# Mean layers with premultiplied aggregation weights and chunks of 3 and 4 blocks; experts' second layer by blocks of inner features

### Which function is being tuned?

```python
# N = 3125 nodes, 256 features, 53,125 directed edges (self loops among them)
x = x + _L0_gnn_ref(_layernorm(x), edge_index, ...)
x = x + _L0_ffn_ref(_layernorm(x)[None], ...)[0]        # 8 experts, top 1
x = x + _L1_gnn_ref(_layernorm(x), ...)                 # mean layers
x = x + _L1_ffn_ref(_layernorm(x)[None], ...)[0]        # gated networks

def _L0_ffn_ref(...):      # capacity C = 489 rows, D = 256, F = 1024
    hmid = relu(einsum('ecd,edf->ecf', buf, w1) + b1[:, None, :])
    ybuf = einsum('ecf,efd->ecd', hmid, w2) + b2[:, None, :]

def _L1_gnn_ref(...):
    h = x @ W_in + b_in
    deg = maximum(segment_sum(ones, dst), 1)[:, None]
    for l in range(3):
        agg = segment_sum(h[src], dst) / deg
        h = relu(agg @ W_agg[l] + h @ W_self[l] + b_hid[l])
    return h @ W_out + b_out
```

### What was edited?

Four things. (1) The mean layers use agg(h) @ W = agg(h @ W): each layer gathers rows that have been multiplied by its aggregation weights already. The products for the next layer (for the last layer: with W_out) are made from the feature-major h_t, which takes the place of the transposes and of the fp32 output product; DVE adds mean and own part. (2) All the mean layers' weights are loaded, bounded, scaled and split in the stage ahead, and the first layer's products are made there. (3) The chunks have 3, 4, 3, 4, 3, 4, 4 blocks, in the gated networks too; at a layer's end the next gather begins with the 21 blocks that are ready. (4) The experts' second layer runs f outside the three part products; two row blocks share a PSUM tile, and one DVE operation reads both.

```diff
 # experts, PE
-                        pe.wait_ge(s_hlo, C0 + KF * (e + 1))
                         for m in range(MT):
-                            pe.wait_ge(s_yo, C0 + MT * e + m - 1)
-                            for n, (a, b) in enumerate(PARTS):
-                                for f in range(KF):
-                                    mm = t_.matmul(py[m % 2][0:rows[m], :], hmp[:, a, f, m * P:m * P + rows[m]], w2p[:, k, b, f, :],
+                            if m % 2 == 0:
+                                pe.wait_ge(s_yo, C0 + MT * (e - 1) + m + 2)
+                            for f in range(KF):
+                                if m == 0:
+                                    pe.wait_ge(s_hlo, C0 + KF * e + f + 1)
+                                for n, (a, b) in enumerate(PARTS):
+                                    mm = t_.matmul(py[m // 2][0:rows[m], m % 2, :], hmp[:, a, f, m * P:m * P + rows[m]], w2p[:, k, b, f, :],
                                                    start=(n == 0 and f == 0), stop=(n == 2 and f == KF - 1))
...
 # chunks
+SIZES = [3, 4, 3, 4, 3, 4, 4]
+PERIOD = SIZES[0] + SIZES[1]
...
 # stage ahead, SP, DVE, ACT, PE
-                    sp.dma_start(dinv[:], bc(io["dinv_dram"], P, 0)).then_inc(s_dl, 16)
+                    for n, name in enumerate(("L1_gnn_W_agg", "L1_gnn_W_self")):
+                        for l in range(LAYERS):
+                            sp.dma_start(w_all[:, n * LAYERS + l], io[name][l].rearrange("(k p) f -> p k f", p=P)).then_inc(s_w32, 16)
...
-                        v.tensor_tensor(hn[:, u, :], pn[u % 2][:], b_in[:], ALU.add).then_inc(s_hn, 1)
...
+                    for i in range(1, 2 * LAYERS + 1):
+                        weights_lo(i)
...
+                    act.wait_ge(s_w32, 16 * (2 * LAYERS + 1))
+                    for i, (l, at) in enumerate(W_OF):
+                        if i >= 2:
+                            act.wait_ge(s_norm, W_OF[i - 2][0] + 1)
+                        nc.scalar.activation(w_abs[:, i % 2], w_all[:, at], ACT.Abs).then_inc(s_wabs, 1)
...
+                    for i in range(1, 2 * LAYERS + 1):
+                        weights_hi(i)
...
-                        for k in range(KD):
-                            mm = t_.matmul(pn[u % 2][:], norm.xt[:, u, k, :], w_in[:, k, :], start=(k == 0), stop=(k == KD - 1))
-                        mm.then_inc(s_pn, 1)
...
+                        for n, (a, b) in enumerate(PARTS):
+                            for k in range(KD):
+                                mm = t_.matmul(pn[u % 2][0:B, 0, :], h_t[:, a, k, bass.ds(t * B, B)], wp[:, 0, b, k, :],
+                                               start=(n == 0 and k == 0), stop=(n == 2 and k == KD - 1))
+                        mm.then_inc(s_pn, 1)
...
 # mean layers, PE
+                    def own(l, ch):
...
                         for m in range(KD):
                             ms = slice(m * P, (m + 1) * P)
                             for n, (a, b) in enumerate(PARTS):
                                 for k in range(KD):
-                                    t_.matmul(pw[m][:, 0:w], wp[:, l, 0, a, k, ms], aggp[:, ch.k, b, k, 0:w], start=(n == 0 and k == 0), stop=False)
-                                for k in range(KD):
-                                    mm = t_.matmul(pw[m][:, 0:w], wp[:, l, 1, a, k, ms], h_t[:, b, k, ch.nodes()], start=False,
-                                                   stop=(n == 2 and k == KD - 1))
-                            mm.then_inc(s_pw, 1)
...
+                                    mm = t_.matmul(pw[m][:, 0:w], wp[:, LAYERS + l, a, k, ms], h_t[:, b, k, ch.nodes()],
+                                                   start=(n == 0 and k == 0), stop=(n == 2 and k == KD - 1))
+                        mm.then_inc(s_ps, 1)
...
+                            for n, (x, y) in enumerate(PARTS):
+                                for k in range(KD):
+                                    mm = t_.matmul(pt[b // 2][:, b % 2, :], h_t[:, x, k, bass.ds((ch.b + b) * B, B)], wp[:, at, y, k, :],
+                                                   start=(n == 0 and k == 0), stop=(n == 2 and k == KD - 1))
...
+                            if pr is None and l:
+                                pe.wait_ge(s_lo, C0 + PAIRS * l - SIZES[-1] // 2)
+                                gather(l, ch, 0, every[:last], True, False)
+                                products(l - 1, Chunk(l - 1, NC - 1))
+                                pe.wait_ge(s_lo, C0 + PAIRS * l)
+                                gather(l, ch, 0, every[last:], False, True)
+                            else:
+                                gather(l, ch, 0, every, True, True)
+                            own(l, ch)
                             if pr is not None:
-                                turn(l, pr)
+                                products(l, pr)
+                            free(ch, 1)
+                            gather(l, ch, 1, every, True, True)
...
 # mean layers, DVE
+                                dve.wait_ge(s_ps, C0 + pr.g + 1)
+                                dve.wait_ge(s_agg, C0 + 2 * (pr.g + 1))
+                                for m in range(KD):
+                                    a = agg[:, pr.k, m, 0:w]
+                                    v.scalar_tensor_tensor(a, a, to_h[:, l:l + 1], pw[m][:, 0:w], ALU.mult, ALU.add).then_inc(s_z, 1)
+                                dve.wait_ge(s_thi, C0 + pr.g + 1)
+                                v.scalar_tensor_tensor(h_t[:, 1, :, pr.nodes()], hs[:, pr.k, :, 0:w], h_scale[:, l + 1:l + 2],
+                                                       h_t[:, 0, :, pr.nodes()], ALU.mult, ALU.subtract).then_inc(s_ht, 1)
...
```

More of the change, by code:

```diff
@@ L1211, in mixture @@
             ph = [s2.ps(f"phe{i}", [P, C]) for i in range(3)]
-            py = [s2.ps(f"pye{i}", [P, D]) for i in range(2)]
+            py = [s2.ps(f"pye{i}", [P, 2, D]) for i in range(2)]
             ptot = s2.ps("ptot_e", [P, 3])
@@ L1419, in step @@
                                 largest(e + 2, k, r + 1, m - 2)
-                            dve.wait_ge(s_mm2, C0 + MT * e + m + 1)
-                            v.scalar_tensor_tensor(yo[0:rows[m], m, :], py[m % 2][0:rows[m], :], inv_y[0:rows[m], k:k + 1],
+                            if m == 1:
+                                dve.wait_ge(s_mm2, C0 + MT * e + 2)
+                                v.scalar_tensor_tensor(yo[:, 0:2, :], py[0][:], inv_y[:, k:k + 1], bc(b2[:, e, :], 2, 1),
+                                                       ALU.mult, ALU.add).then_inc(s_yo, 2)
+                        dve.wait_ge(s_mm2, C0 + MT * (e + 1))
+                        for m in range(2, MT):
+                            v.scalar_tensor_tensor(yo[0:rows[m], m, :], py[1][0:rows[m], m - 2, :], inv_y[0:rows[m], k:k + 1],
                                                    b2[0:rows[m], e, :], ALU.mult, ALU.add).then_inc(s_yo, 1)
@@ L1447, in nodes @@
     def nodes(self):
-        return bass.ds(self.c * CN, self.nb * B)
-PAIRS = -(-NB // 2)
+        return bass.ds(self.b * B, self.nb * B)
+SIZES = [3, 4, 3, 4, 3, 4, 4]
+PERIOD = SIZES[0] + SIZES[1]
+PAIRS = sum(-(-n // 2) for n in SIZES)
+assert len(SIZES) == NC and sum(SIZES) == NB
 def layer(engine, l, step):
@@ L1476, in mean_network @@
     C0 = 4
+    WL = KD * D
     with Space(nc, outer) as s:
         h_t = s.sb("h_t", [P, 2, KD, N], F16)
-        parts = [s.sb(f"parts{i}", [B, 2, NB, D], F16) for i in range(2)]
-        dinv = s.sb("dinv_all", [P, N])
-        w_out = s.sb("w_out", [P, KD, D])
+        parts0 = s.sb("parts0", [B, 2, NB, D], F16)
+        wp = s.sb("wp", [P, 2 * LAYERS + 1, 2, KD, D], F16)
         bias = s.sb("bias", [P, KD * (LAYERS + 1)])
@@ L1500, in mean_network @@
             group = [slice(UN * g, UN * (g + 1)) for g in range(GROUPS)]
-            pn = [s1.ps(f"pn{i}", [B, D]) for i in range(2)]
+            pn = [s1.ps(f"pn{i}", [P, 2, D]) for i in range(2)]
             pf = [s1.ps(f"pf{i}", [P, KD, B]) for i in range(2)]
+            w_abs = s1.sb("w_abs", [P, 2, KD, D])
             w_sq = s1.sb("w_sq", [P, KD, D])
@@ L1543, in _ @@
                     v.tensor_copy(b_sum[:], pb_sum).then_inc(s_col, 1)
+                    for l in range(LAYERS + 1):
+                        dve.wait_ge(s_norm, 2 * (l // 2) + 2)
+                        v.tensor_reduce(w_bound[:, l:l + 1], norms[l], AX.X, ALU.max).then_inc(s_wb, 1)
+                    dve.wait_ge(s_wb, LAYERS + 1)
+                    n = float16_scale(nc, dve, s_wb, LAYERS + 1, w_scale[:], w_inv[:], w_bound[:])
                     dve.wait_ge(s_root, 1)
@@ L1547, in _ @@
                     dve.wait_ge(s_sc, 1)
-                    float16_scale(nc, dve, s_sc, 1, scale[:, 0, 0:1], scale[:, 0, 1:2], bound[:, 0:1])
-                    v.tensor_scalar(bias_s[:], bias[:, 0:KD], scale[:, 0, 0:1], None, ALU.mult).then_inc(s_sc, 1)
-                    dve.wait_ge(s_bin, 16)
+                    n = 1
```

(141 more changed lines are left out.)

175 lines of the change are left out of this document (57 added, 118 removed).

### What did one profiled run look like?

How to read it: one execution, slowest core, us unless ns; L and a number is a source line. 1 busy time by engine, 2 the same in 40 slices (tenths; PEclk the granted TensorE clock), 3 DMA queues, 4 the chain that set the end, 5 groups by cost and what they waited for, 6 DMA issues and landing times. The chain is left out here.

```text
span 1688.4 us, 26273 instructions
## 1 busy us (share of the span) xinstructions
PE 1358.4 (80%) x9391; PEld 958.6 (57%) x9391; DVE 863.2 (51%) x1594; ACT 746.0 (44%) x1133; POOL 163.5 (10%) x205
## 2 busy tenths in 40 slices
PE   2658885799997149889427599999999999987598
PEld 2438885799997126656326444454444445557265
DVE  8479983699983437776179322121121211226455
ACT  0539996678864045665237411111111200014476
POOL 1200000000002511001252400000000000002010
PEclk9968885899996569999659799999999999995799
DMA  7003446946400534240320474637461773501011
GB/s 194 14 1 119 137 134 147 150 89 130 84 2 1 175 105 149 80 142 24 76 70 0 112 149 97 126 60 158 99 144 25 151 145 74 93 2 35 7 37 40
DMA packets 131354, 150.94 MB, mean 89 GB/s; under 512 B 20004, under 2 KB 122704, under 8 KB 130510
## 3 DMA queue, kind: packets, MB, share of 16 engines
q1 hardware_dynamic: 122542, 139.14, 35.9%
q0 software_dynamic: 8736, 10.77, 2.3%
HBM read 115.94 MB, written 34.22 MB: 89 GB/s over the span
## 5 line engine op out<-in xcount | busy, mean ns | idle before, releaser
L1730 PE MATMUL pa<-a_chunk,parts 125*128 125x500 f16 (+1 forms) x2100 | 409.5, 355 | 11.0 <-issue 5.9
L1730 PEld LDWEIGHTS pa<-a_chunk,parts 125*128 125x128 f16 x2100 | 192.6, 98 | 221.2 <-issue 19.6
L1797 ACT ACTIVATE rows_all<-rows_all 128x500 f16<-128x500 f32 (+1 forms) x42 | 24.2, 575 | 395.2 <-DVE rows_all L1862 395.2
L1862 DVE TENSOR_TENSOR rows_all<-pa,dinv_all 128x500 f32<-128x500 f32 (+1 forms) x42 | 26.2, 623 | 336.8 <-PE pa L1730 336.8
L977 PE MATMUL acc<-h,e_hi 125*125 125x257 f16 x1250 | 145.6, 276 | 14.7 <-ACT e_hi L908 14.7
L977 PEld LDWEIGHTS acc<-h,e_hi 125*125 125x125 f16 x1250 | 140.7, 138 | 15.0 <-ACT e_hi L908 15.0
L707 ACT ACTIVATE ai<-count 125x500 f16<-125x500 f32 (+1 forms) x175 | 107.0, 760 | 26.2 <-PE count L748 25.5
L1317 PE MATMUL pye<-w2p,hmp 128*128 128x256 f16 (+1 forms) x768 | 95.2, 290 | 22.6 <-DVE hmp L1408 14.6
L900 ACT ACTIVATE et<-s_part,t_bias 125x500 f32<-125x500 f32 (+1 forms) x175 | 101.0, 653 | 16.0 <-DMA s_part<-s_dram 13.4
L1317 PEld LDWEIGHTS pye<-w2p,hmp 128*128 128x128 f16 (+1 forms) x768 | 81.1, 111 | 36.6 <-issue 22.2
L954 DVE SCALAR_TENSOR_TENSOR et<-et,a_chunk 125x2500 f32<-125x2500 f32 (+1 forms) x35 | 86.6, 2475 | 26.1 <-DMA a_chunk<-AT_dram 26.1
(11 more groups left out here) (426 smaller groups left out, 2232.3 us busy)
## 6 DMA issues: line engine op xcount, KB each, us to landing
a_chunk<-AT_dram SPq DMA_DIRECT2D x22, 2734.4 KB
AT_dram<-at SPq DMA_DIRECT2D x25, 683.6 KB
w<-in_L_ffn_w SPq DMA_DIRECT2D x16, 1024.0 KB, 8.7
a_chunk<-AT_dram SPq DMA_DIRECT2D x22, 317.4 KB
a_chunk<-AT_dram SPq DMA_DIRECT2D x2, 2050.8 KB
buf_dram<-zeros SPq DMA_DIRECT2D x4, 1024.0 KB, 15.0
xe<-buf_dram SPq DMA_DIRECT2D x8, 512.0 KB
ybuf_dram<-yo POOLq DMA_DIRECT2D x24, 128.0 KB, 2.0
```

Source lines behind the costliest of these rows:

```text
L1730: mm = t_.matmul(pa[ch.k][m][:, 0:ch.nb * B], parts[l % 2][:, q, j, m * P:(m + 1) * P], a_chunk[:, ch.k, j, 0:ch.nb * B], start=(q == 0 an ...
```

### What were the times without the change?

| | |
|---|---|
| median of 3 runs | 1695.18 us (1690.7 to 1697.58) |
| the profiled execution | 1689.97 us, span 1688.4 us |
| mean granted TensorE clock | 0.885 |
| PE busy | 1358.4 us, 80% |
| DVE / ACT busy | 863.2 us, 51% / 746.0 us, 44% |
| DMA | 150.94 MB, mean 89 GB/s |

### Faster or slower?

| | before | after |
|---|---|---|
| median | 1694.4 us (4 runs) | 1633.25 us (4 runs, 1627.08 to 1636.49) |
| the profiled execution | 1689.97 us | 1631.97 us |

The account below looks back on a forecast made before the run. The prediction took TensorE to set the time in the mean layers. Its terms, -35 -2 -5 -15 +8 +8 -12, summed to -53 us, giving 1642 us, range 1622 to 1662.

Parts of the forecast that it names:

- the experts: Experts: TensorE waits 14.6 us for the split hidden values; going by inner features starts earlier products sooner, 12 us less.
- the start of the mean layers: Last setup to first gather: about 28 us before, now only the first load of 2.34 MB, about 13 us: 15 less.
- TensorE sets the pace of the mean layers: Mean layers: TensorE sets the time, gathers follow almost without idle time; matmul work 131 us against 96, 35 us less.
- the gains at the layer ends: Mean layers: splitting the gather at layer ends covers about 5 us of bubbles there.
- The longer chain behind each gather: Mean layers: additions, ReLUs and splits, some 5 us; exposed at 18 chunks 90 us, near 1732 us; slower given 0.02.
- the term of 2 us: Mean layers: losing the 125-column gather chunk gives 2 us more.
- The stage ahead: Stage before the mean layers: bounds and six weight splits delay start, lengthen end; dropped bias pass pays part; 8 us added.
- The longer drains: Ends of the last mean layer and gated networks: the last chunk of four blocks lengthens the drains, 8 us added.

### Why was the prediction right, and which of its terms were off?

The forecast was 1642 us, 53 us less; measured were 61 us less, inside its range of 1622 to 1662. Its total came closer than its terms: the experts gave 19 us more than forecast, and the start of the mean layers 8 us less. Two causes of nearly equal size make the outcome. With the experts' part put back alone the kernel took 1664.7 us: the experts' order and tiles are worth 31 us, all that was done in and around the mean layers 30 us.

**TensorE sets the pace of the mean layers: right.** The prediction took it that TensorE is busy there almost without a break, so that 35 us less matmul work (weight products halved, transposes and fp32 output products gone, aggregation weights applied to rows instead) is 35 us less time. With the gains at the layer ends and the longer last drain that is about 38 us from the first gather on, and the traces show 33.1 (547.8 to 514.7 us). TensorE's busy time fell by 34.2 us there, from 533.6 to 499.4. Its idle time hardly changed, 14.2 against 15.3 us, since two parts of it cancel: at the two inner layer ends it fell from 8.0 to 3.1 us (5 forecast), and ahead of the last products it rose from 0.5 to 5.7. With each chunk's own products computed twice, which kept TensorE busy for 45.4 us more, the kernel took 1677.1 us, 44 more: work on TensorE is paid there almost in full. The longer chain behind each gather, named as the way to a slower kernel, was hidden but for 1.6 us at each of the two inner layer ends and the 5.7 us of the last chunk. No run put the old order of the mean layers back alone, so the split of their gain into its parts is read from the traces.

**The chunk sizes: the term of 2 us looked at the wrong thing.** It priced only the slow 125-column matmuls, on the schedule of before. With the old sizes in the changed kernel the time was 1652.6 us, 19 more, though the gated networks ran 5.0 us shorter. There the one-block chunk's step no longer held transposes and had half the weight products; the next 4-block load no longer fitted behind it, and gathers waited for loads twice within the layers, 14.1 us (in the longer case 8.7 of the 19.9 us from a load's issue to its gather, where the kernel of before was idle for 2.8 of 18.2). TensorE was idle for 16 us more from the first gather on, and busy for 6 more. So the premultiplied layers and the sizes belong together: without the sizes the whole change would have brought 42 us, not 61.

**The experts: the term that was mis-sized, 12 us forecast, 31 measured.** The prediction took one row, 14.6 us of waits for the split hidden values, and expected 12 of them back from the order of the features. Three things were missing. The row holds six of eight such waits: those of the last two experts, 2.4 and 3.4 us, have the name "issue" in the profile, so all eight came to 20.4 us. TensorE had a second wait close behind: the third row block of the second layer needs the PSUM tile of the first, and VectorE reads that tile only after splitting the next expert's weights, 2.35 us for each matrix. And behind some of the waits the granted clock fell, as told below. Two things were changed here: TensorE takes the second layer's products feature by feature and waits only for the feature that it needs (features outside), and two row blocks share a PSUM tile, so that no row block needs a tile which the same expert has just filled (VectorE reads the first pair in one operation, the second in two). The four combinations tell them apart, by the time of the experts' stretch and TensorE's idle time in it:

| | one wait, features inside | features outside |
|---|---|---|
| single tiles | 207.6 us, idle 22.6 | 208.1 us, idle 23.2 |
| paired tiles | 198.6 us, idle 20.4 | 176.5 us, idle 1.4 |

The order of the features alone brings nothing: TensorE starts about 2.5 us earlier and then waits 3.1 us for the tile, in a place where before it had waited 0.7 us in three experts and not at all in the others. The tiles alone bring 9 us, only 2.2 of them less idle time. Together they bring 31, because only then is neither wait left, and from the second expert on each takes 21.7 to 21.8 us, which is TensorE's own work (24.9 of each 25 us busy), where it took 25.1 to 25.9. Each alone leaves the other wait in the loop.

About 10 of the 31 us are the same matmuls run faster, at a higher granted clock. Before, TensorE stood still for about 2.5 us in each expert, and in some experts the granted clock then fell: in the kernel with paired tiles alone to 0.65 on average over the 4 us from 684 us, part of that time at 1.2 GHz, and 96 matmuls took 12.32 us there and 10.65 us in most experts. Before, five of eight experts had such slow matmuls (12.2 to 13.5 us for the 96, with no wait inside), with the paired tiles alone two of eight, and in the changed kernel none: the matmuls of the whole stretch, the same in all three kernels, kept TensorE busy for 185.0, 178.2 and 175.1 us, at mean granted clocks of 0.94, 0.97 and 0.98. In the changed kernel the granted clock is 1.00 from 620 to 770 us. The Trainium skill, page "TensorE: Matmul & The Clock Gate", section "A second HAM failure mode: psum-queue depth-cycling", says that short idle spells of PE between groups of matmuls can make its clock swing between the two levels. By that rule the waits cost more than their own length, and the trace agrees in five of the eight experts before. The Trainium skill, page "Perfetto Trace Analysis", section "Matmuls", asks that independent groups rotate through PSUM banks so that one's evacuation overlaps the next. Two tiles did rotate in the kernels with single tiles, and TensorE waited for one of them all the same, 0.7 us in three experts before and 3.1 us in nearly every expert with the features outside: what counted was when the reader came to the tile.

**The start of the mean layers: 15 us forecast, about 7 there.** The prediction set 28 us of loads, bounds and scales against 13 us for the first load alone, from its bytes and an average rate. From the first load issued to the first gather 18.5 us passed, against 25.2 before (947.1 to 972.3); the rest of the 28 was the time ahead of that issue, which did not go. Holding back the other loads until the first chunk had landed left 16.7 us: sharing with the other loads explains about 2 of the 5 us by which the load was longer than forecast.

**The stage ahead: 8 us forecast, about 8 in the sum.** The forecast had a later start and a longer end, paid in part by a bias pass that is dropped. Its first transpose came 11.4 us later, since VectorE began with the tokens only at 830.8 us, after the weights had landed (813.4), their column sums (814.1 to 825) and a chain of small scale operations (to 830.8); from the last transpose to the first load's issue it was 3.2 us more, with six weight splits; and the stage itself ran 6.6 us shorter between its first and last transpose. These parts are read from the traces; none was tried alone, and how much of the 6.6 us is the dropped bias pass stays open.

**The longer drains: right in direction, 8 us forecast for two.** At the end of the mean layers TensorE's wait ahead of the last products grew by 5.2 us. The gated networks' stretch grew by 5.4 us with a last chunk of four blocks and shrank by 5.0 when the chunk sizes of before were put back, with a last chunk of one block. TensorE waited 4.6 us ahead of the last outputs, and the matmuls behind that wait stood 0.21 us apart instead of 0.11 for about 6 us, at a granted clock of 0.50.

### What carries over to other kernels?

Count the waits of a loop by its turns: a row of the profile that names six of eight has the other two under another name. A wait is worth its row only if no other wait stands behind it: follow the engine on for one more turn, to the buffer that it needs next and to what its reader does first. When two fixes each bring little, try them together, since each may only uncover the wait that the other removes. Where the granted clock falls behind a wait, the wait costs more than its own length. And when work leaves the pacing engine, check anew whether each step still covers the load behind it, the shortest step first.

### What did the runs show of the hardware that was not expected?

An idle spell of about 2.5 us of TensorE was followed by a fallen clock in some experts and not in others: in one and the same kernel the same 96 matmuls took 12.32 us behind one wait of 2.54 us and 10.65 us behind another of 2.54 us. What decides between the two stays open. A load of 2.3 MB, with the other loads of the stage held back, landed 16.7 us after its issue, though the rate had fallen from some 220 GB/s to 54 and less some 5 us before.
